# A pairwise field kernel: GpSimd's share of the products taken by single banks, and a re-ordered start

**Profile.** One profiled execution on the slowest core, in us unless ns is written; L12 is line 12 of the kernel. 1 busy time (PEld: TensorE's weight loads), 2 busy tenths in 40 slices (PEclk: granted clock), 3 DMA queues, 4 the chain that ended last, 5 costly groups with the idle time before them and its releaser, 6 DMA issues.

```text
span 562.5 us, 21228 instructions
## 1 busy us (share of the span) xinstructions
PE 552.7 (98%) x9984; PEld 198.4 (35%) x9984; DVE 521.4 (93%) x456; ACT 52.1 (9%) x58; POOL 488.8 (87%) x173
## 2 busy tenths in 40 slices
PE   6999999999999999999999999999999999999996
PEld 1322233333455433333333333353333333333332
DVE  3899999999999999999999999999999999999985
ACT  0001001000021000110001000011000101002000
POOL 1699999699989999999999799699996999899794
PEclk9999999999999999999999999999999999999999
DMA  8997258665899976879998569565779745979921
GB/s 270 405 319 159 58 151 179 143 142 121 183 204 245 316 167 144 264 192 233 321 279 199 124 140 220 113 152 124 177 163 205 172 125 113 195 175 235 224 52 40
DMA packets 36568, 104.67 MB, mean 186 GB/s; under 512 B 3840, under 2 KB 19712, under 8 KB 30592
## 3 DMA queue, kind: packets, MB, share of 16 engines
q0 software_dynamic: 6624, 48.24, 43.8%
q1 hardware_dynamic: 29712, 54.80, 29.9%
q10 hardware_dynamic: 144, 0.26, 0.1%
HBM read 50.86 MB, written 4.19 MB: 98 GB/s over the span
## 4 chain that ended last, share of the span: by engine, by line
PE 94%; DMA 1%; DVE 1%; POOLq 1%; POOL 1%; SPq 1%; issue 0%; DVEq 0%
PE tps L384 76%; PE rps L441 19%; DMA xs<-x_t 1%; DVE prod L484 1%; POOLq L195 1%; POOL prod L370 1%; SPq L285 0%; SPq L284 0%; SPq L265 0%; DVE sums L489 0%; DVEq L482 0%
## 5 line engine op out<-in xcount | busy, mean ns | idle before, releaser
L484 DVE TENSOR_TENSOR prod<-tps,mult 128x1024 f32<-128x1024 f32 x454 | 520.3, 1215 | 34.5 <-PE tps L384 33.1
L384 PE MATMUL tps<-xs,weights 64*32 64x512 f32 x7936 | 468.8, 592 | 3.6 <-DMA xs<-x_t 3.2
L370 POOL TENSOR_TENSOR prod<-prod 128x2048 f32<-128x2048 f32 x76 | 348.1, 4592 | 39.8 <-DVE prod L484 37.5
L384 PEld LDWEIGHTS tps<-xs,weights 64*32 64x32 f32 x7936 | 154.8, 106 | 291.0 <-DVE prod L484 147.6
L441 PE MATMUL rps<-prod,ones_quad 64*32 64x512 f32 x2016 | 136.9, 589 | 0.8 <-POOL prod L370 0.8
L356 POOL TENSOR_TENSOR prod<-prod,mult 128x1024 f32<-128x1024 f32 x42 | 105.8, 2520 | 3.5 <-ACT prod L326 3.5
L326 ACT ACTIVATE prod<-tps 128x1024 f32<-128x1024 f32 x42 | 43.1, 1027 | 405.9 <-PE tps L384 405.9
L441 PEld LDWEIGHTS rps<-prod,ones_quad 64*32 64x32 f32 x2016 | 43.4, 107 | 65.5 <-issue 60.8
L368 POOL DMA_DIRECT2D prod<-prod x46 | 40.3, 876 | 22.9 <-DVE prod L484 19.8
L315 ACT ACTIVATE sums<-rps 128x512 f32<-128x512 f32 x15 | 8.2, 596 | 100.5 <-PE rps L441 100.5
L453 PE MATMUL tps<-prod 64*32 64x512 f32 x32 | 3.7, 1056 | 1.5 <-DVE prod L471 1.5
## 6 DMA issues: line engine op xcount, KB each, us to landing
prod<-prod POOLq DMA_DIRECT2D x46, 1024.0 KB, 9.1
xs<-x_t SPq DMA_DIRECT2D x33, 512.0 KB, 9.7
weights<-w_t SPq DMA_DIRECT2D x124, 128.0 KB, 6.1
mult<-x_multipliers SPq DMA_DIRECT2D x15, 1024.0 KB, 9.2
sums_t<-sums SPq DMA_DIRECT2D x15, 256.0 KB, 4.2
mult<-x_multipliers SPq DMA_DIRECT2D x4, 256.0 KB, 6.7
xs<-x_t SPq DMA_DIRECT2D x2, 256.0 KB, 4.0
sums_t<-sums ACTq DMA_DIRECT2D x1, 256.0 KB, 2.6
```

Of the source, the lines that this page charges most:

```text
L370: nc.gpsimd.tensor_tensor(total, total, other, ALU.add).then_inc(added, 1)
L384: last = nc.tensor.matmul(tps[32 * q:32 * q + 32, buf, row, :], weights[E * row:E * row + E, slot, at:at + 32], x_part(row, tile_of(row, f ...
L484: nc.vector.tensor_tensor(into, tps[:, i % TBUF], multiplier(m, h, c), ALU.mult).then_inc(prod_ready, 1)
```

**Starting point.**

| | before |
|---|---|
| median of 3 runs | 564.25 us (562.98 to 566.34) |
| the profiled execution, time | 564.26 us |
| its span | 562.5 us |
| TensorE (PE) busy | 552.7 us, 98% |
| VectorE (DVE) busy | 521.4 us, 93% |
| GpSimd (POOL) busy | 488.8 us, 87% |
| ScalarE (ACT) busy | 52.1 us, 9% |
| mean granted clock of TensorE | 0.997 |

**Task.**

```python
row, col = np.triu_indices(num_fields, k=1)
p = x[:, row]
q = x[:, col]
out = jnp.einsum('bni,oni,bno->bn', p, kernel, q)
```

**Change tried.** Four things are changed. The chunk marked by a capital now gives only its bank 0 to ScalarE and GpSimd, and VectorE multiplies bank 1; every chunk therefore passes VectorE. `PLAN` is another: 65 capitals instead of 42, 76 additions on GpSimd as before, 44 by DMA instead of 46, and 4 halves left apart (0, 1, 5 and 123) instead of 2 (1 and 123). The chunks of the first two halves are made by turns, column chunk 0 of both first, with loads split and ordered to match; it is always chunk (0, 0) of a half that is shared. Ahead of the second half's first chunk stand two rounds of eight matmuls of zeros into `rps`, whose result nobody reads.

```diff
-CHUNKS = [(m, h, c) for m in range(NH) for h, c in QUARTERS]
-PLAN = ("guGgdGdGdGgGggdgDgdGgddGggDgDggdGdDDGggDggDgDgGdggDggDdGgGggdG"
-        "gdgDgdgGdgDgdGgdgDggDggDGgdgDgDgddGgdGgggDgDDGdggDgdGdGdgggggu")
+FIRST_CHUNKS = [(m, h, c) for c in range(2) for m in range(2) for h in range(2)]
+CHUNKS = FIRST_CHUNKS + [(m, h, c) for m in range(2, NH) for h, c in QUARTERS]
+
+def made_by(m):
+    return 6 if m == 0 else 4 * m + 4
+
+PLAN = ("uuggGUDGDgGDGgGDgDGdDggDdgGdDGGggGgdGDGgggDGdgGdgGdDGgDGgDggGg"
+        "DGddgGDgDGgdGdgDGDgDggDgGDGDgdGDGDGGDggGGDGDgdgGGdGdgDGdgggggu")
...
 def by_gpsimd(m, h, c):
-    return (h, c) == ((0, 0) if m else (0, 1)) and PLAN[m].isupper()
+    return (h, c) == (0, 0) and PLAN[m].isupper()
...
-            load_weights(0)
-            for h, c in QUARTERS:
+            for c in range(2):
                 part = slice(c * CH, c * CH + CH)
-                if h == 0:
-                    sp.dma_start(xs[:, 0, part], x[0, :, part]).then_inc(first_x_loaded[c], 16)
-                sp.dma_start(mult[:, 0, h, part], xm[HALVES[0][0][0], :, h, part]).then_inc(first_mult_loaded[h][c], 16)
+                for k in range(2):
+                    if c == 0:
+                        load_weights(k)
+                    sp.dma_start(xs[:, k, part], x[k, :, part]).then_inc(first_x_loaded[k][c], 16)
+                    if k == 0:
+                        for h in range(2):
+                            sp.dma_start(mult[:, 0, h, part],
+                                         xm[HALVES[0][0][0], :, h, part]).then_inc(first_mult_loaded[h][c], 16)
...
-                        nc.scalar.activation(prod0[:, m % P0BUF, c], tps[:, i % TBUF], ACT.Copy).then_inc(taken, 1)
+                        nc.scalar.activation(prod0[:, m % P0BUF, c, 0], tps[:, i % TBUF, 0], ACT.Copy).then_inc(taken, 1)
...
-                        nc.gpsimd.tensor_tensor(into[:, c], into[:, c], multiplier(m, h, c),
+                        nc.gpsimd.tensor_tensor(into[:, c, 0], into[:, c, 0], multiplier(m, h, c),
                                                 ALU.mult).then_inc(multiplied, 1)
...
+                if i >= TBUF:
+                    pe.wait_ge(prod_ready, i - TBUF + 1)
+                    if by_gpsimd(*CHUNKS[i - TBUF]):
+                        pe.wait_ge(taken, gpsimd_before(i - TBUF + 1))
...
+            def unread(banks):
+                for row in range(2):
+                    for q in range(4):
+                        rows = slice(E * row, E * row + E)
+                        nc.tensor.matmul(banks[32 * q:32 * q + 32, row, :], zeros[rows, 0:32], zeros[rows, :],
+                                         start=True, stop=True)
...
+            for i, (m, h, c) in enumerate(CHUNKS):
+                if (m, h, c) == (1, 0, 0):
+                    unread(rps)
+                    unread(rps)
+                make_chunk(i)
+                if i + 1 < made_by(m):
+                    continue
...
+                bank = 1 if by_gpsimd(m, h, c) else 0
+                nc.vector.tensor_tensor(into[:, bank:], tps[:, i % TBUF, bank:],
+                                        multiplier(m, h, c).unsqueeze(1).to_broadcast([128, 2 - bank, CH]),
+                                        ALU.mult).then_inc(prod_ready, 1)
```

More of the change, by code:

```diff
@@ L88, with chunks_of @@
 QUARTERS = [(0, 0), (0, 1), (1, 0), (1, 1)]
-CHUNKS = [(m, h, c) for m in range(NH) for h, c in QUARTERS]
-def chunks_before(m):
-    return 4 * m
-PLAN = ("guGgdGdGdGgGggdgDgdGgddGggDgDggdGdDDGggDggDgDgGdggDggDdGgGggdG"
-        "gdgDgdgGdgDgdGgdgDggDggDGgdgDgDgddGgdGgggDgDDGdggDgdGdGdgggggu")
+FIRST_CHUNKS = [(m, h, c) for c in range(2) for m in range(2) for h in range(2)]
+CHUNKS = FIRST_CHUNKS + [(m, h, c) for m in range(2, NH) for h, c in QUARTERS]
+def made_by(m):
+    return 6 if m == 0 else 4 * m + 4
+def chunks_of(m):
+    return [(i, h, c) for i, (n, h, c) in enumerate(CHUNKS) if n == m]
+PLAN = ("uuggGUDGDgGDGgGDgDGdDggDdgGdDGGggGgdGDGgggDGdgGdgGdDGgDGgDggGg"
+        "DGddgGDgDGgdGdgDGDgDggDgGDGDgdGDGDGGDggGGDGDgdgGGdGdgDGdgggggu")
 DMA_ADDS = {m for m in range(NH) if PLAN[m] in "dD"}
@@ L104, in by_gpsimd @@
 def by_gpsimd(m, h, c):
-    return (h, c) == ((0, 0) if m else (0, 1)) and PLAN[m].isupper()
+    return (h, c) == (0, 0) and PLAN[m].isupper()
 def gpsimd_before(i):
     return sum(by_gpsimd(*chunk) for chunk in CHUNKS[:i])
-def dve_before(i):
-    return i - gpsimd_before(i)
 def gpsimd_adds_before(m):
@@ L154, in transfers_in_order @@
     out = []
-    for m in range(1, NH):
+    for m in range(2, NH):
         out.append((m - WLEAD, m, ("weights", m)))
@@ L158, in transfers_in_order @@
         for b in range(2):
-            if (k, b) == (0, 0):
+            if k < 2 and b == 0:
                 continue
@@ L217, in build @@
         mult_loaded = [sem(f"multipliers_{s}_loaded") for s in range(MBUF)]
-        first_x_loaded = [sem(f"first_x_chunk_{c}_loaded") for c in range(2)]
+        first_x_loaded = [[sem(f"first_x_{k}_chunk_{c}_loaded") for c in range(2)] for k in range(2)]
         first_mult_loaded = [[sem(f"first_multipliers_{h}_chunk_{c}_loaded") for c in range(2)] for h in range(2)]
@@ L235, in multiplier @@
             part = slice(c * CH, c * CH + CH)
-            return mult[:, multiplier_of(m) % MBUF, h, part].unsqueeze(1).to_broadcast([128, 2, CH])
+            return mult[:, multiplier_of(m) % MBUF, h, part]
         def wait_for_x(engine, k, b):
-            if (k, b) != (0, 0):
-                engine.wait_ge(x_loaded[k], 16 * (b + (k > 0)))
+            if k > 1 or b:
+                engine.wait_ge(x_loaded[k], 16 * (b + (k > 1)))
         def wait_for_multiplier(engine, m):
@@ L253, in wait_for_products @@
             def wait_for_products(m):
-                end = chunks_before(m + 1)
-                sp.wait_ge(prod_ready, dve_before(end))
+                end = made_by(m)
+                sp.wait_ge(prod_ready, end)
                 if gpsimd_before(end):
@@ L262, in load_weights @@
                 if m >= WBUF:
-                    sp.wait_ge(t_ready, chunks_before(m - WBUF + 1))
+                    sp.wait_ge(t_ready, made_by(m - WBUF))
                 sp.dma_start(weights[:, slot, :], w[JOBS.index(HALVES[m][0])]).then_inc(weights_loaded[slot], 16)
@@ L268, in load_x @@
                 if b:
-                    sp.wait_ge(t_ready, chunks_before(halves_with_tile(k, 0)[-1] + 1))
+                    sp.wait_ge(t_ready, made_by(halves_with_tile(k, 0)[-1]))
                 sp.dma_start(xs[:, k, :], x[k, :, b * HB:(b + 1) * HB]).then_inc(x_loaded[k], 16)
@@ L321, in _ @@
             for m in range(NH):
-                for i, (h, c) in enumerate(QUARTERS, chunks_before(m)):
+                for i, h, c in chunks_of(m):
                     if by_gpsimd(m, h, c):
                         act.wait_ge(t_ready, i + 1)
-                        nc.scalar.activation(prod0[:, m % P0BUF, c], tps[:, i % TBUF], ACT.Copy).then_inc(taken, 1)
+                        nc.scalar.activation(prod0[:, m % P0BUF, c, 0], tps[:, i % TBUF, 0], ACT.Copy).then_inc(taken, 1)
                 last = summed_through(stored) - 1
@@ L355, in _ @@
                         pool.wait_ge(taken, gpsimd_before(i + 1))
-                        nc.gpsimd.tensor_tensor(into[:, c], into[:, c], multiplier(m, h, c),
+                        nc.gpsimd.tensor_tensor(into[:, c, 0], into[:, c, 0], multiplier(m, h, c),
                                                 ALU.mult).then_inc(multiplied, 1)
                 if m not in UNADDED:
-                    end = chunks_before(m + 1)
-                    pool.wait_ge(prod_ready, dve_before(end))
+                    end = made_by(m)
+                    pool.wait_ge(prod_ready, end)
                     if gpsimd_before(end) > gpsimd_before(end - 4):
@@ L395, in wait_for_add, with make_chunk @@
                     pe.wait_ge(added, gpsimd_adds_before(m + 1))
-            def half(m):
+            def make_chunk(i):
+                m, h, c = CHUNKS[i]
                 job, b = HALVES[m]
                 slot = m % WBUF
[L400 to L419, removed]
+                if (h, c) == (0, 0):
+                    pe.wait_ge(weights_loaded[slot], 16 * (m // WBUF + 1))
+                    for k in sorted(tiles_of(job)):
+                        if (k, b) not in seen:
+                            seen.add((k, b))
+                            wait_for_x(pe, k, b)
+                if m < 2 and h == 0:
+                    pe.wait_ge(first_x_loaded[m][c], 16)
+                if i >= TBUF:
+                    pe.wait_ge(prod_ready, i - TBUF + 1)
+                    if by_gpsimd(*CHUNKS[i - TBUF]):
+                        pe.wait_ge(taken, gpsimd_before(i - TBUF + 1))
+                if (h, c) == (1, 0) and m >= P1BUF and m - P1BUF not in UNADDED:
+                    wait_for_add(m - P1BUF)
+                last = chunk(job, slot, h, c, i % TBUF)
+                last.then_inc(t_ready, 1)
             def sum_half(m):
```

(31 more changed lines are left out.)

**Estimate beforehand.** TensorE and VectorE were taken to bound the kernel together. VectorE's start, work, waits and ending summed to 559 us of span; with 1.8 us from span to time and a small lean below, 559.5 us, 8 times in 10 within 553 to 566.

**After the run.** New time over old: 0.9964, so close to no change.

The changed kernel takes 562.04 us (median of 11 runs, 559.72 to 564.53) against 564.15 us (11 runs, 562.96 to 566.34): a ratio of 0.9964, 95% interval 0.9949 to 0.9979. It is 2.1 us quicker, less than 0.5%. The profiled execution took 560.22 us, the second quickest of the 11, so its span of 558.4 us shows more than the usual gain (the execution at the median had a span of 560.2); a second trace, further down, stands on the other side.

What follows compares the result with a forecast made beforehand.

Steps and rivals of the forecast that it cites:

- That both engines bind together: Whole kernel: TensorE needs 533 of the 562.5 us, VectorE works 520.3 and waits 34.5, nearly all for TensorE.
- VectorE's work: VectorE's multiplies: 431 whole and 65 one-bank ones take 494 + 40 = 534 us, 14 more than before.
- the 0.69 us that the forecast started from: One-bank multiply on VectorE: the 512-wide copy's 0.69 us, less 0.07, gives a cost of about 0.62 us.
- The start: First two halves: made by turns, the second needs only half of the second x tile; 2.5 us taken off.
- Waits behind the start: Steady part: smaller, more frequent relief cuts some 25 us of VectorE's idle time to about 11.
- The sum of the prediction: VectorE's span: first multiply at 6.6, work 534, waits 1.5 and 11, last sums and store about 6: 559 us.
- The lean below the sum: Whole time: set a little below the sum, at 559.5 us, as relief is also spread over the early stretch.
- The way to the other side: Whole kernel: equal engine rates and a three-buffer queue leave as many waits, about 570 us; slower was given 0.15.

**Why the prediction was partly right, and its size wrong.**

The change was forecast to bring the kernel from 564.25 to 559.5 us, 4.7 us less. It brought 562.04 us over 11 runs (2.1 less, ratio 0.9964, interval 0.9949 to 0.9979) and 561.36 in another 12. That lies in the stated range of 553 to 566 us, but within 0.5% of the kernel before, which had been given a chance of 0.19.

Both kernels copy finished sums out of `rps` after 12 halves and after each 16 more, and these copies are milestones. Each kernel has two traces. The main cause of the outcome: a gain of 2.3 to 3.5 us is made ahead of the first copy (at 85.0 and 85.2 us, before at 88.5 and 87.5), and behind it there is none that lasts, since VectorE takes on about as much work as it saves in waits. Over the 96 halves between the first and the seventh copy it worked 400.8 us and idled 19.0 before, and worked 411.0 and idled 8.1 after (411.6 and 10.0 in the second trace). Those halves took 419.8 us in both traces of before, and 419.1 and 421.6 in those of after.

- **That both engines bind together: right.** TensorE takes 0.857 us for a chunk or a sum, and 16 halves are 80 of them, so that its floor for those 96 halves is 6 x 80 x 0.857 = 411.4 us; every variant needed 419 to 422, with VectorE's multiplies anywhere between 520 and 542 us in the whole kernel. There were 8.4 us to be had, and a change on VectorE's side alone got none that stayed in both traces.
- **VectorE's work, forecast 534 us: right.** The traces have 532.5 and 533.1. A one-bank multiply takes 683 ns by itself, for the 0.69 us that the forecast started from.
- **The start, forecast 2.5 us: right in kind, and mis-sized by 0.4 or 1.4.** With the new start alone (whole chunks shared, the letters of before from the third half on) the eighth multiply ended 2.9 us earlier, but TensorE's two sums of the first half, now left apart, followed at once, the next chunk went to ScalarE, and VectorE stood 1.56 us; 2.1 us remained at the first copy against the first trace of before and 1.1 against the second. The kernel took 563.26 us, ratio 0.9989 (0.9970 to 1.0008). The trace that the forecast was made from had the slower start of the two: TensorE stood 3.17 us for the second x tile, and the next four chunks took 5.36 us at a granted clock of 0.83 over 10 to 20 us; in the second trace it stood 1.60 us, and they took 3.67 at 1.00. The unread matmuls gave nothing that shows: without them the first copy stood at 85.04 us, at the same granted clock of 1.00.
- **Waits behind the start, forecast to fall from 25 to 11 us: nearly right, mis-sized by 0.8 and 2.6.** They were 11.8 us in the first trace (18.3 less 4.81, 1.00 and 0.71), in an execution of 560.2 us, and 13.6 in the second (20.3 less 4.64, 1.00 and 1.04), of 562.9. About 1 us of this difference can be put to TensorE standing for its own instructions, which come in packets over a DMA queue: beyond the usual pause of 0.27 us between groups of loads, stops at a packet's end came to 3.1 us in the first trace and 4.1 in the second, against 1.3 and 1.8 in those of before. The sum of the prediction had no term for them. How much of the usual run's time they make isn't shown, for only two executions have a trace.
- **The lean below the sum, 1.4 us: wrong.** The terms added up to 559 us of span, which with 1.8 us is about 561. The forecast went down to 559.5 because the relief is spread over the early stretch. But the waits of that stretch are part of the 25 and 11 us already: behind the start and ahead of the first copy they fell from 3.8 to 1.5 us, and the sum holds that. The early gain exists: with the new sharing alone, on the old start, the first copy stood 1.0 to 2.0 us earlier. It did not last: the 96 halves behind it took 421.6 us instead of 419.8, and that kernel took 563.01 us, no different from before (0.9997, 0.9971 to 1.0023). Its stops at the ends of instruction packets came to 3.4 us, against 1.3 and 1.8 before, so they may be what took the gain back; this is not shown. This step took the forecast from a gain of 3.3 us to one of 4.7, more than twice the measured; the rest of the miss, about 1 us, is in the start and the waits.
- **The way to the other side, equal rates and as many waits as before: it did not happen** with 65 shares, for waits fell by 14 to 16 us. (Its own sum, 564.25 and 14 less 2.5, is nearer 576; the 570 needs 6 us of waits saved.) With 42 shares the time did rise, but in another way: the same kernel with the same 42 chunks shared by one bank instead of two took 565.44 us against 563.26, with 19.4 us less waiting and 21.7 more work. So in this kernel one-bank shares pay only when there are more of them.

The first trace's span, 558.4 us, is near the 559 of the sum, and that is in part luck: this execution was the second quickest of 11, and the one at the median had 560.2.

Open is which share of the 2.1 us belongs to the start and which to the sharing. By the medians of kernels with one of them alone each gives about 1 us, by the ratios 0.6 and 0.2, and each interval holds 1. Open too is why the stops are longer with one-bank sharing (2.0 to 4.1 us in a trace, against 0.7 to 1.8 with whole shares), and what they cost in executions that have no trace.

**What to carry to other kernels.**

Where two engines wait for each other, work moved to the one that waits may only fill its waits: write down work plus waits for it, and take as gain no more than what the other engine's own floor leaves (here 8.4 us of 420). Compare milestones that both kernels share, not only the sums: they showed in two rows that the gain was made in the first 85 us and that the rest was nearly an even exchange. A gain in one stretch is not to be added to a sum that covers the whole span, for it is in there already.

**What the hardware showed that was not expected.**

- TensorE stood for its own instructions. In programs of some 10,000 matmuls it stopped one to four times in a trace for 0.7 to 1.7 us where 0.27 is usual; the load counts of the five longest in the two traces of the changed kernel lie multiples of 126 load-matmul pairs apart, one packet of instructions. In all 23 cases of eight traces TensorE went on 2.2 to 2.5 us after such a packet began. The page names such a stop "issue".
- The granted clock fell at the start of one execution of the kernel before and not of the other. After a stop of 3.17 us four chunks took 5.36 us, with a granted clock of 0.50 (1.2 GHz) from 13 to 15 us; after one of 1.60 us they took 3.67. Of 48 further executions 20 had a mean clock of 0.997 or less, and of 57 with the new start none.
- One and the same kernel, the changed one, spreads over 559.7 to 565.9 us, and the two traces of the changed kernel differ by 2.7 us of span, as much as the change is worth. Either trace alone would have told a wrong size.
